# Local attention: the mask moves from TensorE into VectorE's row maximum, and k goes ahead of q

**Trace summary.** The page is one execution under the profiler, slowest core; times in us unless marked ns, Lnnn a source line. Parts: engine busy times, 40 slices in busy tenths (PEclk is TensorE's granted clock), DMA queues, the critical chain, the costliest instruction groups (busy, mean ns, idle before and its releaser), DMA issues. The chain is left out here.

```text
span 3928.1 us, 51446 instructions
## 1 busy us (share of the span) xinstructions
PE 3315.6 (84%) x18352; PEld 1997.2 (51%) x18352; DVE 2446.8 (62%) x3414; ACT 1837.8 (47%) x3892; POOL 1531.3 (39%) x970
## 2 busy tenths in 40 slices
PE   8599999488989889789898799799378888888894
PEld 4244443345555545455555555433155655556773
DVE  8488886456565522155656433268589999996533
ACT  2178788145555511155555411145467777773100
POOL 4100000233333311133333221135499999995503
PEclk9699999799999989999999999899699999999897
DMA  5946650610000041100000032133355251413573
GB/s 160 146 60 73 73 72 12 206 32 18 21 18 21 12 142 49 65 14 21 18 21 18 19 103 64 56 115 141 120 205 181 85 191 54 188 54 124 180 218 118
DMA packets 282792, 342.57 MB, mean 87 GB/s; under 512 B 71556, under 2 KB 217836, under 8 KB 281900
## 3 DMA queue, kind: packets, MB, share of 16 engines
q1 hardware_dynamic: 268732, 315.54, 29.2%
q10 hardware_dynamic: 10736, 15.38, 1.2%
q0 software_dynamic: 3072, 8.39, 0.7%
HBM read 231.21 MB, written 107.48 MB: 86 GB/s over the span
## 5 line engine op out<-in xcount | busy, mean ns | idle before, releaser
L2330 POOL TENSOR_TENSOR H_feed<-H_ndu,H_bs 128x1024 f32<-128x1024 f32 x256 | 595.0, 2364 | 5.3 <-DMA H_bs<-between_bc 2.8
L709 ACT ACTIVATE B_probs<-B_p_exp,B_key_bias 128x512 f32<-128x512 f32 (+3 forms) x768 | 393.0, 582 | 109.0 <-PE B_p_exp L753 78.7
L643 DVE TENSOR_REDUCE B_part_max<-B_p_max 128x1 f32<-128x512 f32 (+3 forms) x768 | 375.4, 546 | 95.1 <-PE B_p_max L730 92.5
L1230 ACT ACTIVATE D_probs<-D_scores,D_neg,D_rq 128x256 f32<-128x256 f32 x512 | 281.6, 564 | 237.5 <-DVE D_neg L1148 237.5
L2301 ACT ACTIVATE H_decay<-H_ndt,H_rate 128x1024 f32<-128x1024 f32 x256 | 287.8, 1125 | 197.3 <-DVE H_turning L2383 102.8
L1089 POOL TENSOR_TENSOR D_rnorm<-D_norm,D_power 128x8 f32<-128x8 f32 x64 | 106.1, 1658 | 633.4 <-DVE D_norm L1107 633.4
L727 PE MATMUL B_p_max<-B_k,B_q 100*128 100x512 bf16 (+3 forms) x768 | 256.4, 340 | 40.0 <-DMA B_key_bias<-in_key_bias 34.1
L1644 PE MATMUL E_p_ag<-E_hT,E_w 128*128 128x512 f32 x640 | 284.7, 605 | 2.0 <-ACT E_hT L1600 2.0
L2383 DVE TENSOR_TENSOR_SCAN H_turning<-H_decay,H_feed 128x1024 f32<-128x1024 f32 x112 | 253.5, 2274 | 24.7 <-POOL H_feed L2330 21.9
L2434 PE MATMUL H_p_y<-H_minus,H_sT 128*128 128x128 f32 x1792 | 232.2, 286 | 35.7 <-ACT H_sT L2286 35.7
L2434 PEld LDWEIGHTS H_p_y<-H_minus,H_sT 128*128 128x128 f32 x1792 | 223.5, 199 | 75.7 <-ACT H_sT L2286 55.7
(11 more groups left out here) (265 smaller groups left out, 7056.4 us busy)
## 6 DMA issues: line engine op xcount, KB each, us to landing
H_bs<-between_bc SPq DMA_DIRECT2D x64, 512.0 KB, 7.3
H_cs<-between_bc SPq DMA_DIRECT2D x36, 512.0 KB, 7.9
B_q<-between_q_parts SPq DMA_DIRECT2D x96, 128.0 KB
B_k<-between_k_parts SPq DMA_DIRECT2D x96, 128.0 KB
D_base<-between_z SPq DMA_DIRECT2D x64, 128.0 KB
between_z<-D_z SPq DMA_DIRECT2D x64, 128.0 KB, 1.7
E_rest<-between_z SPq DMA_DIRECT2D x16, 512.0 KB, 5.5
between_sz<-F_sz SPq DMA_DIRECT2D x8, 1024.0 KB, 4.2
```

The source lines that it names most:

```text
L643: nc.vector.reduce_max(part_max[:, g % 2, kc, qb, h:h + 1], p_max[:, n % 3, 0:keys], AX.X).then_inc(maxed, 1)
L709: nc.scalar.activation(probs[:, x % PROBS, skip:512], p_exp[:, n % SCORES, skip:512], ACT.Exp, bias=key_bias[:, g % SETS, kb - 4 * Q + 4, ...
L1230: last = nc.scalar.activation(probs[:, place[m], :, :].rearrange("p a b -> p (a b)"), scores[:, place[m], :, :].rearrange("p a b -> p (a b ...
L2330: nc.gpsimd.tensor_tensor(feed[:, n % AHEAD, :], ndu[:, g % 2, :], bs[:, s, :], ALU.mult).then_inc(fed, 1)
```

**Old kernel.**

| what | before |
|---|---|
| median of 3 runs | 3925.37 us |
| the profiled execution's own time | 3929.91 us |
| its span | 3928.1 us |
| busy over the span: PE, DVE, ACT, POOL | 84%, 62%, 47%, 39% |
| stretch 1000 to 1100 us (window phase): PE, DVE, ACT, POOL | 90.34, 58.30, 52.27, 30.43 us |
| stretch 2600 to 2650 us (front phase): PE, DVE, ACT, POOL | 47.29, 44.26, 27.61, 28.74 us |
| granted TensorE clock in both stretches | 1.00 of full speed |

**Task.**

```
h = shift_token(x)                       # half the features come from the token before
q, k, v = split(h @ wqkv)
q, k = l2norm(q) * qs, l2norm(k) * ksc   # norm per head
q, k = rotary_xpos(q, k)
sim = 8 * q @ k.T                        # own window and the one before: 128 x 256 per head
sim = where(i < j or i > j + 128 or j == -1, -max, sim)
x = x + (softmax(sim) @ v) @ wo
```

**Patch.** In the window phase the mask is kept in float32 and PE's identity matmuls go. VectorE makes, for each head, one operation that adds the mask to the scores, writes the sum back to PSUM and gives the row's maximum. The q/k projection makes k first and signals each half by itself; squares, norms, rotation and sums are split into k and q, the sum of q goes from GpSimd to VectorE, and k is transposed ahead of q. In the front phase VectorE takes the next chunk's statistics between its copies out of PSUM and normalises ahead of the convolution, GpSimd makes the inverse deviation ahead of the series, and ScalarE does the convolution's last SiLUs after it has copied the next chunk's transposes.

```diff
-        mask = a.sb("mask", [P, 3, 2, P], BF16)
+        mask = a.sb("mask", [P, 3, 2, P])
...
-            def rotated(i):
+            def inverses(i):
                 u = i % 2
+                pool.wait_ge(norm_ready[1], i + 1)
                 ... # k's norm ** -0.5, as before
-                pool.wait_ge(qab_ready, i + 1)
-                reached(pool, qk_turned, i)
-                nc.gpsimd.tensor_tensor(qr[:, :, :], qka[:, 0, :, :], qkb[:, 0, :, :], ALU.add).then_inc(q_rotated, 1)
+                pool.wait_ge(norm_ready[0], i + 1)
                 ... # q's norm ** -0.5, as before
...
-            def norms(i):
-                dve.wait_ge(squared, i + 1)
-                nc.vector.tensor_reduce(norm2[:, i % 2, :], square[:, :, :], AX.X, ALU.add).then_inc(norm_ready, 1)
+            def norms(i, m):
+                dve.wait_ge(squared[m], i + 1)
+                nc.vector.tensor_reduce(norm2[:, i % 2, m, :], square[:, m, :, :], AX.X, ALU.add).then_inc(norm_ready[m], 1)
...
+            def rotate(i, m):   # the three products for k (m = 1) or q (m = 0) alone, 512 columns
+                ...
+            def sum_k(i):
+                nc.vector.tensor_tensor(ksum[:, :, :], qka[:, 1, :, :], qkb[:, 1, :, :], ALU.add).then_inc(k_summed, 1)
+
+            def sum_q(i):
+                reached(dve, qk_turned, i)
+                nc.vector.tensor_tensor(qr[:, :, :], qka[:, 0, :, :], qkb[:, 0, :, :], ALU.add).then_inc(q_rotated, 1)
...
             def maxima(i):
+                kind = 2 if starts(i) else i % 2
...
-                    nc.vector.tensor_reduce(top[:, 4 * n:4 * n + 4].rearrange("p (b a) -> p a b", b=2),
-                                            scores[:, 4 * n:4 * n + 4, :, :]
-                                            .rearrange("p (a b) s k -> p a b (s k)", a=2), AX.X, ALU.max)
+                    for m in range(4 * n, 4 * n + 4):
+                        heads = scores[:, place[m], :, :].rearrange("p s k -> p (s k)")
+                        nc.vector.tensor_tensor_reduce(heads, heads, mask[:, kind, :, :].rearrange("p s k -> p (s k)"),
+                                                       1.0, NEG * 4.0, ALU.add, ALU.max, top[:, m:m + 1])
...
                 maxima(i)
                 if i + 1 < TILES:
-                    norms(i + 1)
-                    rotate(i + 1, i)     # with turned(i) and invert(i) in its middle
+                    norms(i + 1, 1)
+                    rotate(i + 1, 1)
+                    sum_k(i + 1)
+                turned(i)
+                if i + 1 < TILES:
                     scale(i + 1)
+                invert(i)
+                if i + 1 < TILES:
+                    norms(i + 1, 0)
+                    rotate(i + 1, 0)
+                    sum_q(i + 1)
                 divide(i)
...
                 exps(i, 0)
                 if i + 1 < TILES:
-                    squares(i + 1)
+                    squares(i + 1, 1)
                 exps(i, 1)
+                if i + 1 < TILES:
+                    squares(i + 1, 0)
                 put_pT(i)
...
-                for m in range(2):
+                for m in (1, 0):
                     for k in range(KD):
                         last = nc.tensor.matmul(p_qk[:, m, :], hT[:, i % 2, k, :], ...)
-                last.then_inc(qk_done, 1)
+                    last.then_inc(qk_done, 1)
...
-                    for slot in range(4 * n, 4 * n + 4, 2):
-                        nc.tensor.matmul(scores[:, slot:slot + 2, :, :]..., ident_b[:, :], mask[...], start=True, stop=False)
                     for m in range(4 * n, 4 * n + 4):
                         last = nc.tensor.matmul(scores[:, place[m], :, :]..., qkT[strip, 0, ...], qkT[strip, 1, ...],
-                                                start=False, stop=m % 4 >= 2)
+                                                start=True, stop=True)
...
 # front phase, VectorE's list for chunk k
-                    for m in range(XT):
-                        put_xin(k, m)
+                    put_xin(k, 0)
+                    if k + 1 < K:
+                        statistics(k + 1, (0, 1))
+                    put_xin(k, 1)
+                    if k + 1 < K:
+                        statistics(k + 1, (2, 3))
+                        variance(k + 1)
+                    put_xin(k, 2)
+                    put_xin(k, 3)
+                    if k + 1 < K:
+                        normalise(k + 1)
                     convolve(k)
-                if k + 1 < K:
-                    statistics(k + 1)
                 if k >= 2:
                     logs_first(k - 2)
-                if k + 1 < K:
-                    normalise(k + 1)
-                if k >= 2:
                     logs_second(k - 2)
```

More of the change, by code:

```diff
@@ L940, in phase_window @@
         ident = a.sb("ident", [P, P])
-        ident_b = a.sb("ident_b", [P, P], BF16)
         band = a.sb("band", [P, 2, P])
-        mask = a.sb("mask", [P, 3, 2, P], BF16)
+        mask = a.sb("mask", [P, 3, 2, P])
         wqkv = a.sb("wqkv", [P, KD, 3 * INNER])
@@ L951, in phase_window @@
         hT = a.sb("hT", [P, 2, KD, P])
-        square = a.sb("square", [P, 2 * LH, LD])
-        norm2 = a.sb("norm2", [P, 2, 2 * LH])
+        square = a.sb("square", [P, 2, LH, LD])
+        norm2 = a.sb("norm2", [P, 2, 2, LH])
         rnorm = a.sb("rnorm", [P, 2, 2, LH])
@@ L992, in phase_window @@
         v_done = a.sem("v_done")
-        squared = a.sem("squared")
-        norm_ready = a.sem("norm_ready")
+        squared = [a.sem(f"squared_{n}") for n in "qk"]
+        norm_ready = [a.sem(f"norm_ready_{n}") for n in "qk"]
         inverse_ready = a.sem("inverse_ready")
         rq_ready = a.sem("rq_ready")
-        qab_ready = a.sem("qab_ready")
+        ab_ready = [a.sem(f"ab_ready_{n}") for n in "qk"]
         q_rotated = a.sem("q_rotated")
@@ L1074, in _ @@
             pool.drain()
-            nc.gpsimd.tensor_copy(ident_b[:, :], ident[:, :])
             nc.gpsimd.tensor_copy(mask[:, 0, 0, :], band[:, 0, :])
@@ L1085, in _ @@
                                         ).then_inc(rope_ready, 1)
-            def rotated(i):
+            def inverses(i):
                 u = i % 2
-                pool.wait_ge(norm_ready, i + 1)
-                nc.gpsimd.tensor_tensor(rnorm[:, u, 1, :], norm2[:, u, LH:2 * LH], power[:, :], ALU.pow)
+                pool.wait_ge(norm_ready[1], i + 1)
+                nc.gpsimd.tensor_tensor(rnorm[:, u, 1, :], norm2[:, u, 1, :], power[:, :], ALU.pow)
                 pool.drain()
                 nc.gpsimd.tensor_scalar(rnorm[:, u, 1, :], rnorm[:, u, 1, :], 1e12, None, ALU.min).then_inc(inverse_ready, 1)
-                pool.wait_ge(qab_ready, i + 1)
-                reached(pool, qk_turned, i)
-                nc.gpsimd.tensor_tensor(qr[:, :, :], qka[:, 0, :, :], qkb[:, 0, :, :], ALU.add).then_inc(q_rotated, 1)
-                nc.gpsimd.tensor_tensor(rnorm[:, u, 0, :], norm2[:, u, 0:LH], power[:, :], ALU.pow)
+                pool.wait_ge(norm_ready[0], i + 1)
+                nc.gpsimd.tensor_tensor(rnorm[:, u, 0, :], norm2[:, u, 0, :], power[:, :], ALU.pow)
                 pool.drain()
@@ L1100, in _ @@
             for i in range(TILES):
-                rotated(i)
+                inverses(i)
         @block.vector
         def _(dve):
-            def norms(i):
-                dve.wait_ge(squared, i + 1)
-                nc.vector.tensor_reduce(norm2[:, i % 2, :], square[:, :, :], AX.X, ALU.add).then_inc(norm_ready, 1)
-            def rotate(i, between=None):
+            def norms(i, m):
+                dve.wait_ge(squared[m], i + 1)
+                nc.vector.tensor_reduce(norm2[:, i % 2, m, :], square[:, m, :, :], AX.X, ALU.add).then_inc(norm_ready[m], 1)
@@ L1110, in rotate @@
+            def rotate(i, m):
                 lo, hi = slice(0, HALF_D), slice(HALF_D, LD)
-                qk = p_qk[:, :, :].rearrange("p a (h d) -> p a h d", h=LH)
+                src = p_qk[:, m, :].rearrange("p (h d) -> p h d", h=LH)
                 def table(n, s):
-                    return (rope[:, i % BLOCKS, n::2, s].rearrange("p a (b d) -> p a b d", b=1)
-                            .broadcast_to([P, 2, LH, s.stop - s.start]))
+                    return (rope[:, i % BLOCKS, 2 * m + n, s].rearrange("p (b d) -> p b d", b=1)
+                            .broadcast_to([P, LH, s.stop - s.start]))
@@ L1117, in rotate @@
                 dve.wait_ge(rope_ready, min(i, BLOCKS - 1) + 1)
[L1118 to L1125, removed]
@@ L1126, in rotate @@
-                dve.wait_ge(qab_ready, i + 1)
-                nc.vector.tensor_tensor(ksum[:, :, :], qka[:, 1, :, :], qkb[:, 1, :, :], ALU.add
-                                        ).then_inc(k_summed, 1)
+                dve.wait_ge(squared[m], i + 1)
+                nc.vector.tensor_tensor(qka[:, m, :, :], src, table(0, slice(0, LD)), ALU.mult)
+                nc.vector.tensor_tensor(qkb[:, m, :, lo], src[:, :, hi], table(1, lo), ALU.mult)
```

(64 more changed lines are left out.)

**After the run.** The edit saved 3.4% of the run time.

The kernel after takes 3789.74 us (median of four runs, 3787.73 to 3791.65) against 3926.18 us for the kernel before in the same series (3919.38 to 3927.59): a ratio of the means of 0.9656, with a 95% interval of 0.9639 to 0.9672. That is 136 us less where 88 were forecast, and 0.26 us beneath the low end of the range given. The profiled execution took 3791.31 us, its span is 3789.5 us.

A forecast was written before the change was run, and what follows sets the result against it. No engine is full in the window stage; a serial tile loop bounds it, falling from 17.91 to 16.6 us: 1.3 us less, 64 times, 83 us. With 5 us from the front: 3838 us, range 3790 to 3895.

The forecast's parts named there:

- What bounds the tile: Window stage: no engine full, a tile is one loop; VectorE's own sequence binds after the second transposes, period 16.6 us.
- The road to the exponentials: Window tile: mask matmuls leave, about 0.5 us ahead of the first scores; each half's reduction becomes 1.8 instead of 1.23 us.
- The fear that it runs at half the rate: Fused add and maximum at 0.7 us each or more, delaying VectorE 1.4 us: about 3935 us; slower by over 0.2%: 0.07.
- the times from the exponentials to the division: Window tile: second transposes start about 9.0 us instead of 10.2, VectorE reaches the division about 14.1 instead of 15.06.
- the prediction's own two savings on ScalarE: Window tile: ScalarE's 1.43 us wait for the projection and half of its 1.02 us square leave the path.
- The tail behind the division: End of a window tile: 0.7 us for the division and 1.75 us of output projection, giving a 16.6 us period.
- q's sum on VectorE: Window tile: VectorE takes over q's sum at 0.69 us, while k's scaling should lose the company of GpSimd's sum.
- The front phase: Front of the state-space layer: moved statistics fill some of VectorE's 33.3 us wait for the projections, an estimated 5 us.

**Why the direction was right and the gain too small.**

**The main cause.** In the window phase a tile is one serial loop, and the piece of it that shrank is the one up to VectorE's first norms: they start 6.01 us into a tile instead of 7.99, and the division and the next tile follow. It takes both parts of the change for the whole of this to reach the end of the tile. With the mask's move alone, the q/k projection starts at 1.93 instead of 3.19 us, the norms at 6.72, and the kernel took 3850.27 us. The split square on top of it brings the other 0.71 us: with k and q squared together again, all else as after the change, the norms were back at 6.72 us and the kernel took 3832.84 us instead of 3789.74. With the new order alone (the front's lists included), the mask still on TensorE, the norms came at 6.02 us, but the tile took 16.65 us and not 15.81, and the kernel 3835.97 us. The 64 tiles at 2.05 us each (17.90 and 15.85 us, the mean from the first to the last residual of each layer) make 131 of the 136 us; with the front phase as it was before, the kernel took 3795.14 us, so the remaining 5 us are the front's.

**The two parts don't add.** Alone the mask's move gave 76 us and the reordering 90 (with the front's 5 to 9 in it), together 136 and not 166. The reordering alone brings the norms to 6.02 us already, but VectorE then waits 1.00 us ahead of the division, because TensorE, with the masks still in its list, ends last. So what the mask's move is worth depends on what it is added to. By itself it lets the projection and the norms start earlier; on top of the reordering it gives 46 us, and these come from the shorter list of TensorE (the division at 13.14 us instead of 14.07), not from the norms.

**What bounds the tile:** half right. A loop with no full engine was forecast, and that held: with k and q squared together again, the 0.71 us by which the norms came later came out whole at the end of the tile. VectorE's own sequence was forecast to bind up to the division. It does so only together with a second road: in the kernel after, VectorE's sum of q ends at 1056.52 us and ScalarE's copy of the inverse, which comes over TensorE, at 1056.51; the division starts at 1056.60. With q's sum on GpSimd, VectorE's list was 0.69 us shorter and the division still came at 13.13 us.

**The road to the exponentials:** right. 0.5 us less in front of the scores and about as much more for VectorE's maxima; the exponentials start at 3.19 instead of 3.20 us. The fused operation was estimated at 0.45 us and took 457 ns; the four of a half and what follows them took 1.71 us to the start of the negation where 1.8 were put in. The fear that it runs at half the rate, 0.7 us or more, did not come true. The trace shows the operation as two instructions, the second an accumulator read of 141 ns, and they start every 0.38 us all the same. This agrees with the Trainium skill, VectorE: DVE Perf Modes, section Two Vector instructions with no wait between them: an operation that also writes out its accumulator is two instructions.

**The step that failed: the times from the exponentials to the division were put too late.** The prediction had the second transposes of the probabilities start at 9.0 us instead of 10.2, and let VectorE reach the division at 14.1 us. They came at 8.41 and 13.14. So 0.59 us of the miss lies ahead of the second transposes and 0.37 us between them and the division. For the first piece: of 10.2 us, the prediction's own two savings on ScalarE, the wait of 1.43 us and half of the 1.02 us square, leave 8.3 us; it does not say why it put 9.0. For the second: VectorE's sequence took 7.13 us from the norms to the division (1049.47 to 1056.60), while the durations of its 13 instructions in that tile add up to 7.79. Records of neighbouring VectorE instructions overlap, so that adding them counts some time twice. The kernel before shows the same: eight instructions of 7.44 us in all fill 7.07 us from the norms to the division. A sequence laid out by adding durations comes out too long by about what was missed here; that the 14.1 us were reached in this way is not shown, as the prediction gives no durations for it. The tail behind the division was mis-sized the other way, 2.45 us against 2.67. The three together are 0.74 us per tile, some 47 us in 64 tiles, nearly all of the 48 by which the gain was underestimated; they put the median 0.26 us below the range.

**q's sum on VectorE:** right in kind. VectorE's run from norms to division did not get longer (7.07 and 7.13 us), since the 0.69 us for q's sum were paid by k's scaling, which fell from 1584 to 681 ns. With the sum alone put back on GpSimd the kernel took 3807.92 us, 18 more, though the division came no later: TensorE then waits 0.88 us in a tile for the sum before it can turn q, and the output projection behind it starts late. There the scaling stayed at 681 ns and GpSimd's sum took 1266 ns, where the two had taken 1584 and 1768 in the kernel before, overlapping each other. The Trainium skill, SBUF — State Buffer, section Who interferes with whom, says that a VectorE instruction with two SBUF inputs contends with a GpSimd instruction that reads SBUF; k's scaling and q's sum are such a pair, and these numbers agree.

**k in front of q:** a minor point. With q in front in every list the kernel took 3800.34 us, some 10 us more; k's scaling then waits 0.20 us a tile for its inverse norm.

**The front phase:** right in size. 5 us were estimated. With the front phase alone as it was before, the kernel took 3795.14 us, 5.4 more by the medians, and the phase 9.0 us more by the traces; the intervals of the two ratios overlap. VectorE's wait for the projections fell by 16.1 us over the phase, while its busy time rose by 6.9. The estimate had no term for that rise: the normalisations grew by 33.2 us in all, with GpSimd's two long operations now beside them, while the first operations of the convolution fell by 19.1.

**What stays open:** how much of the 5 to 9 us of the front each of its four reorderings gave was not tried, nor what it would give with the normalisations kept clear of GpSimd's long operations. Why the prediction put the second transposes at 9.0 us is not known.

**What to carry to other kernels.**

Lay out a loop by the distance from start to start of neighbouring instructions, not by their durations: over 13 instructions on one engine the difference was 0.7 us of 7.8 here. When two changes act on one loop, look for the list that ends last after each of them alone; here the early norms were worth their full 2 us only once TensorE's list was shorter too. And split a block at the point where the first engine in the loop stands waiting: half a projection and half a square, early, gave 43 us here, while which half went first gave some 10.

**What the runs showed that was not expected.**

In the kernel after, two roads reach the division within 0.01 us of each other, VectorE's list and the inverse over TensorE and ScalarE. Shortening VectorE's alone gains nothing there: with q's sum put back on GpSimd, VectorE's list was 0.69 us shorter and the division came no earlier.

GpSimd's 512-column sum of q took 1768 ns in the kernel before and 1266 ns in the one with the sum put back on GpSimd, where it runs beside neither k's sum nor k's scaling. The same places in the kernel before:

```profile
1067.98 0.69 DVE L1127 TENSOR_TENSOR D_ksum<-D_qka,D_qkb 128x512 f32<-128x512 f32 x1
1068.03 1.77 POOL L1094 TENSOR_TENSOR D_qr<-D_qka,D_qkb 128x512 f32<-128x512 f32 x1 [1.47 <-DVE D_qkb L1125]
...
1068.76 1.58 DVE L1134 TENSOR_TENSOR D_kr<-D_ksum,D_rnorm 128x512 f32<-128x512 f32 x1
...
1069.76 2.12 POOL L1095 TENSOR_TENSOR D_rnorm<-D_norm,D_power 128x8 f32<-128x8 f32 x1
```

These times fit one reading, which no run here singles out: of each overlapping pair, the one that started second pays. k's sum started first and took the 0.69 us that it takes in every kernel here. GpSimd's sum, started during k's sum, took 0.50 us more than with neither of the two beside it, and k's scaling, started during GpSimd's sum, 0.90 us more than in the kernel after. GpSimd's power operation on 8 columns, started during the scaling, took 2.12 us, where it took 1.67 in the kernel after.

Not every such pair costs time. In the kernel after, k's sum starts during a power operation:

```profile
1050.24 1.66 POOL L1087 TENSOR_TENSOR D_rnorm<-D_norm,D_power 128x8 f32<-128x8 f32 x1 [9.34 <-DVE D_norm L1103]
...
1051.45 0.69 DVE L1121 TENSOR_TENSOR D_ksum<-D_qka,D_qkb 128x512 f32<-128x512 f32 x1
```

The sum took its usual 0.69 us, and the power operation the 1.66 us that k's also took in the kernel before.
